# Second pass over the adjacency opened with three row blocks instead of two, in a fused two-layer graph kernel

**Profiler page.** One profiled execution on the slowest core, in us unless ns is written; L12 is line 12 of the kernel. 1 busy time (PEld: TensorE's weight loads), 2 busy tenths in 40 slices (PEclk: granted clock), 3 DMA queues, 4 the chain that ended last, 5 costly groups with the idle time before them and its releaser, 6 DMA issues.

```text
span 703.0 us, 10454 instructions
## 1 busy us (share of the span) xinstructions
PE 679.7 (97%) x3090; PEld 561.3 (80%) x3090; DVE 569.3 (81%) x1092; ACT 385.0 (55%) x502; POOL 13.8 (2%) x35
## 2 busy tenths in 40 slices
PE   4999999999999999999999999999999799999997
PEld 3887888888888888888888888888777578888885
DVE  6986669668866966886696688779999899999996
ACT  6887433642553364255336425643853477777773
POOL 0100000000000000000000000000000000000000
PEclk9999999999999999999999999999999999999999
DMA  8985452453345254334524433584796799999951
GB/s 322 398 297 185 153 177 96 169 170 124 129 149 179 90 160 175 124 137 140 189 90 153 174 125 143 193 284 147 229 373 239 258 403 397 385 405 385 383 222 30
DMA packets 47380, 150.81 MB, mean 215 GB/s; under 512 B 5072, under 2 KB 9328, under 8 KB 47360
## 3 DMA queue, kind: packets, MB, share of 16 engines
q1 hardware_dynamic: 45984, 146.30, 58.1%
q0 software_dynamic: 1376, 4.29, 1.6%
HBM read 144.27 MB, written 6.29 MB: 214 GB/s over the span
## 4 chain that ended last, share of the span: by engine, by line
PE 85%; DVE 8%; issue 3%; ACT 2%; DMA 1%; DVEq 0%; ACTq 0%
PE bank L804 26%; PE bank L806 25%; PE bank L805 25%; DVE psums L648 4%; PE bank L860 2%; PE bank L849 1%; PE bank L847 1%; PE bank L846 1%; DVE adj_lo L548 1%; PE bank L874 1%; ACT adj_hi L372 1%; DVE psums L645 1%; DMA y<-x 1%; PE bank L867 1%; DVE psums L654 0%
## 5 line engine op out<-in xcount | busy, mean ns | idle before, releaser
L548 DVE TENSOR_TENSOR adj_lo<-adj_raw,adj_hi 128x1024 fp32r<-128x1024 f32 x208 | 250.6, 1221 | 42.8 <-ACT adj_hi L372 36.3
L372 ACT ACTIVATE adj_hi<-adj_raw 128x1024 fp32r<-128x1024 f32 x160 | 168.6, 1060 | 172.7 <-PE bank L806 170.0
L804 PE MATMUL bank<-adj_hi,h_hi 128*128 128x512 f32 x512 | 203.0, 396 | 7.3 <-DVE adj_lo L548 5.8
L805 PE MATMUL bank<-adj_lo,h_hi 128*128 128x512 f32 x512 | 199.6, 390 | 0.0
L806 PE MATMUL bank<-adj_hi,h_lo 128*128 128x512 f32 x512 | 199.5, 390 | 0.0
L804 PEld LDWEIGHTS bank<-adj_hi,h_hi 128*128 128x128 f32 x512 | 96.4, 188 | 28.7 <-DVE adj_lo L548 4.4
L648 DVE SCALAR_TENSOR_TENSOR psums<-bank,node,psums 128x128 f32<-128x128 f32 x384 | 108.1, 344 | 9.9 <-PE bank L806 1.2
L806 PEld LDWEIGHTS bank<-adj_hi,h_lo 128*128 128x128 f32 x512 | 96.2, 188 | 20.3
L805 PEld LDWEIGHTS bank<-adj_lo,h_hi 128*128 128x128 f32 x512 | 96.4, 188 | 18.9
L804 PE MATMUL bank<-adj_hi,x_hi 128*128 128x512 f32 x252 | 98.2, 390 | 0.0
L806 PE MATMUL bank<-adj_hi,x_lo 128*128 128x512 f32 x252 | 98.1, 389 | 0.0
(11 more groups left out here) (96 smaller groups left out, 522.1 us busy)
## 6 DMA issues: line engine op xcount, KB each, us to landing
adj_raw<-adj_t SPq DMA_DIRECT2D x208, 512.0 KB, 4.0
more_raw<-adj_t SPq DMA_DIRECT2D x48, 512.0 KB, 6.3
y<-x SPq DMA_DIRECT2D x4, 512.0 KB, 9.2
staged<-x SPq DMA_DIRECT2D x8, 256.0 KB, 11.5
x_kept<-x_new POOLq DMA_DIRECT2D x8, 256.0 KB, 2.8
node_b_kept<-node_b_new POOLq DMA_DIRECT2D x8, 256.0 KB, 3.2
x<-x_kept SPq DMA_DIRECT2D x8, 256.0 KB, 4.0
node_b<-node_b_kept SPq DMA_DIRECT2D x8, 256.0 KB, 4.4
```

Of the source, the lines that this page charges most:

```text
L372: nc.scalar.activation(adj_hi[:, c % RING, :], adj_raw[:, c % RAW_RING, :], ACT.Copy).then_inc(hi_ready, 1)
L548: nc.vector.tensor_tensor(adj_lo[:, c % RING, :], adj_raw[:, c % RAW_RING, :] if raw is None else raw, adj_hi[:, c % RING, :].bitcast(F32) ...
L804: nc.tensor.matmul(acc, hi, right_hi, start=start, stop=False)
L805: nc.tensor.matmul(acc, hi, right_lo, start=False, stop=False)
```

**Timings so far.**

| what | before |
|---|---|
| median of 3 runs | 706.22 us |
| profiled execution, own time | 704.68 us |
| its span in the profile | 703.0 us |
| TensorE matmul busy | 679.7 us (97%) |
| VectorE busy | 569.3 us (81%) |
| ScalarE busy | 385.0 us (55%) |
| DMA moved | 150.81 MB, mean 215 GB/s |

**Reference program.**

```python
# x, x2: 4096 x 128; adj: 4096 x 4096, all float32
h = relu(layernorm(x))
o1 = adj @ h;   o1 = o1 * (2 + eps1)          # ax + (1 + eps) * ax
o2 = adj @ x2;  o2 = o2 * (2 + eps2)
for i in range(3):                            # two small MLPs, 128 x 128
    o1 = relu(o1 @ W1[i].T + b1[i]); o2 = relu(o2 @ W2[i].T + b2[i])
x = x + concat(o1, o2) @ Wm.T + bm
h = relu(layernorm(x))
node = h @ V1                                 # 4096 x 16
y = sum_k node[:, k] * (h @ V2[k])            # 16 products of 128 x 128 ("pair products")
out = x + relu(adj @ y + node @ b)
```

**Modification.** The second pass opens with 14 chunks each of blocks 0, 1 and 2 (48 steps in all with their last two chunks, 32 before); block 2 accumulates in a bank of its own. The node work of block 7 has its steps moved to later chunks, and the 16 pair banks go to 21 steps (three banks in four steps) where they took 8 (two a step). The three accumulators are copied out and turned back after the opening or in block 3, in which VectorE finishes blocks 0 and 1. In the last block of the first pass, one VectorE step (`act_lo_part`) follows the adjacency chunk instead of preceding it. In the first block, `eps_plus_2` moves from chunk 15 to chunk 9, and ScalarE's two waits behind it move past the first three chunks of block 1.

```diff
-SECOND_PASS = {"mlp": (2, 4, 6), "merge": 8, "turn": 12, "aux": 14, "pair": lambda n: 15 + n // 2}
+SECOND_PASS = {"mlp": (3, 5, 7), "merge": 9, "turn": 14, "aux": 16, "pair": lambda n: 17 + n * 4 // 3}
+OPEN = 3
...
-    opening = ([(0, c) for c in range(LATE)] + [(1, c) for c in range(LATE)]
-               + [(b, c) for c in range(LATE, CHUNKS) for b in range(2)])
-    END_OF_0 = opening.index((0, CHUNKS - 1))
+    opening = ([(b, c) for b in range(OPEN) for c in range(LATE)]
+               + [(b, c) for b in range(OPEN) for c in range(LATE, CHUNKS)])
+    OPEN_STEPS = len(opening)
+    def used_at(b, c):
+        return BLOCKS * CHUNKS + opening.index((b, c)) + 1
...
-    y_late_at = [5, 2 * LATE, 2 * LATE + 2]
+    y_late_at = [5, 2 * LATE + 2, OPEN * LATE - 1]
...
+        acc_open = [bank[0], bank[1], bank[2]]
...                                                          # ScalarE
-            sc.wait_ge(scale_ready, 1)
-            sc.wait_ge(square_lo_ready, 1)
-
...
                 if c > 0:
                     pair_hi_part(c + 1)
+            sc.wait_ge(scale_ready, 1)
+            sc.wait_ge(square_lo_ready, 1)
...
-                if at == 2 * CHUNKS - 1:
-                    take_accy(0, 0, BLOCKS * CHUNKS + END_OF_0 + 1)
+            take_accy(acc_open[0], 0, used_at(0, CHUNKS - 1))
+            for c in range(CHUNKS):
+                second_hi_part(OPEN, c)
+                if c == 1:
+                    take_accy(acc_open[1], 1, used_at(1, CHUNKS - 1))
+                if c == 3:
+                    take_accy(acc_open[2], 0, used_at(2, CHUNKS - 1))
...                                                          # VectorE
-                         (14, square_lo_part), (15, eps_plus_2),
+                         (14, square_lo_part), (9, eps_plus_2),
...
-            act_lo_part(BLOCKS - 1, 0)
...
+                if at == LAG:
+                    act_lo_part(BLOCKS - 1, 0)
...
+            for c in range(CHUNKS):
+                adj_lo_part(OPEN + BLOCKS, c, raw=long_ring(c))
+                if c == 3:
+                    finish(0, 0)
+                if c == 5:
+                    finish(1, 1)
...                                                          # TensorE
+                if c == 0 and b == BRANCHES:
+                    pe.wait_ge(node_ready, BLOCKS * 2)
-                second_pass_chunk(b, c, at, BLOCKS * CHUNKS + at)
+                second_pass_chunk(acc_open[b], c, at, BLOCKS * CHUNKS + at)
                 for step in work.get(at, []):
                     step()
-            turn_back(0, 0)
+                if at == OPEN_STEPS - 2:
+                    turn_back(0, 0)
+            turn_back(1, 1)
+            for c in range(CHUNKS):
+                second_pass_chunk(acc_y[1], c, c, (OPEN + BLOCKS) * CHUNKS + c)
+                if c == 3:
+                    turn_back(2, 0)
```

More of the change, by code:

```diff
@@ L48, in two_layer_graph_kernel @@
     LATE = CHUNKS - BLOCK // P // PER_CHUNK
-    opening = ([(0, c) for c in range(LATE)] + [(1, c) for c in range(LATE)]
-               + [(b, c) for c in range(LATE, CHUNKS) for b in range(2)])
-    END_OF_0 = opening.index((0, CHUNKS - 1))
-    kept_at = [0, 0] + [2 * g - 3 for g in range(2, BLOCKS - 1)] + [2 * LATE]
+    opening = ([(b, c) for b in range(OPEN) for c in range(LATE)]
[3 more added lines that the diff above has]
+        return BLOCKS * CHUNKS + opening.index((b, c)) + 1
+    kept_at = [0, 0] + [2 * g - 3 for g in range(2, BLOCKS - 1)] + [2 * LATE + 6]
     MORE_SLOTS_AT = SECOND_PASS["merge"] + LAG + RAW_RING
@@ L140, in long_ring_count @@
         def long_ring_count(b, c):
-            rounds = BLOCKS * CHUNKS // RAW_RING + 2 * CHUNKS // RAW_RING if c < RAW_RING else 0
-            return (b - 2 + rounds + 1) * 16
+            rounds = (BLOCKS + OPEN) * CHUNKS // RAW_RING if c < RAW_RING else 0
+            return (b - OPEN + rounds + 1) * 16
         x2_raw = staged
@@ L295, in _ @@
                     for early in range(RAW_RING, RAW_RING + 4):
-                        load_long(2, early)
+                        load_long(OPEN, early)
                 for g in range(BLOCKS):
@@ L303, in store, with second_pass_block @@
                 sp.dma_start(out_tiles[b], out_buf[parity][:]).then_inc(out_stored[parity], 16)
-            def second_pass_block(b, parity):
+            def second_pass_block(b, parity, stores):
                 for c in range(CHUNKS):
@@ L309, in second_pass_block @@
                     load_long(b, c)
-                    if c == 3:
-                        store(b - 3, 1 - parity)
+                    if c in stores:
+                        store(*stores[c])
             for c in range(RAW_RING):
-                slot_free(BLOCKS + 2, c)
-                load_long(2, c)
+                slot_free(BLOCKS + OPEN, c)
+                load_long(OPEN, c)
                 if c == 0:
@@ L320, in _ @@
                 if c % 2 == 1:
[L321 to L325, removed]
+                    load_long(OPEN, CHUNKS - 4 + c // 2)
+            second_pass_block(OPEN + 1, 0, {6: (0, 0), 8: (1, 1)})
+            for b in range(OPEN + 2, BLOCKS):
+                second_pass_block(b, b % 2, {3: (b - 3, 1 - b % 2)})
             store(BLOCKS - 3, 1)
@@ L490, in y_hi_part, with take_accy @@
                 nc.scalar.activation(y_hi[:, t, :], y[:, t, :], ACT.Copy).then_inc(y_hi_ready, 1)
-            def take_accy(b, parity, chunks):
+            def take_accy(acc, parity, chunks):
                 sc.wait_ge(chunk_used, chunks)
-                nc.scalar.activation(act_f32[:, parity, :], acc_y[parity][:], ACT.Copy).then_inc(accy_out, 1)
+                nc.scalar.activation(act_f32[:, parity, :], acc[:], ACT.Copy).then_inc(accy_out, 1)
             def first_pass_block(b, early):
@@ L519, in _ @@
             work = node_work(BLOCKS - 1, SECOND_PASS)
-            for at in range(LAG, 2 * CHUNKS):
+            for at in range(LAG, OPEN_STEPS):
                 adj_hi_part(BLOCKS, at)
@@ L533, in second_pass_block @@
                     if c == LAG - 1:
[L534 to L539, removed]
+                        take_accy(acc_y[1 - parity], 1 - parity, (b + BLOCKS) * CHUNKS)
+            with sc.Fori(0, PAIRS - 2) as pair:
+                second_pass_block(pair * 2 + 4, 0)
+                second_pass_block(pair * 2 + 5, 1)
+            take_accy(acc_y[1], 1, 2 * BLOCKS * CHUNKS)
         @block.vector
@@ L792, in second_pass_block @@
                         finish(b - 2, parity)
-            with ve.Fori(0, PAIRS - 1) as pair:
-                second_pass_block(pair * 2 + 2, 0)
-                second_pass_block(pair * 2 + 3, 1)
+            with ve.Fori(0, PAIRS - 2) as pair:
+                second_pass_block(pair * 2 + 4, 0)
+                second_pass_block(pair * 2 + 5, 1)
             finish(BLOCKS - 2, 0)
@@ L934, in _, with second_pass_chunk @@
                         step()
-            def second_pass_chunk(parity, c, at, used):
+            def second_pass_chunk(acc, c, at, used):
                 pe.wait_ge(lo_ready, used + 1)
-                times_adj(acc_y[parity], y_hi, y_lo, c, at % RING).then_inc(chunk_used, 1)
+                times_adj(acc, y_hi, y_lo, c, at % RING).then_inc(chunk_used, 1)
             def turn_back(b, parity):
                 pe.wait_ge(accy_out, b + 1)
-                pe.wait_ge(out_ready, b - parity + 1)
+                if not isinstance(b, int) or b >= 2:
+                    pe.wait_ge(out_ready, b)
                 for j in range(TILES):
@@ L954, in _ @@
                         pe.wait_ge(y_lo_ready, n + 1)
-                if c == 0:
+                if c == 0 and b < BRANCHES:
                     pe.wait_ge(act_hi_ready[b], (BLOCKS - 1) * LAYERS + 1)
-                second_pass_chunk(b, c, at, BLOCKS * CHUNKS + at)
+                if c == 0 and b == BRANCHES:
+                    pe.wait_ge(node_ready, BLOCKS * 2)
+                second_pass_chunk(acc_open[b], c, at, BLOCKS * CHUNKS + at)
                 for step in work.get(at, []):
                     step()
-            turn_back(0, 0)
+                if at == OPEN_STEPS - 2:
[5 more added lines that the diff above has]
+                    turn_back(2, 0)
             def second_pass_block(b, parity):
                 for c in range(CHUNKS):
-                    second_pass_chunk(parity, c, c, (b + BLOCKS) * CHUNKS + c)
+                    second_pass_chunk(acc_y[parity], c, c, (b + BLOCKS) * CHUNKS + c)
                     if c == 1:
                         turn_back(b - 1, 1 - parity)
-            with pe.Fori(0, PAIRS - 1) as pair:
-                second_pass_block(pair * 2 + 2, 0)
-                second_pass_block(pair * 2 + 3, 1)
+            with pe.Fori(0, PAIRS - 2) as pair:
+                second_pass_block(pair * 2 + 4, 0)
+                second_pass_block(pair * 2 + 5, 1)
             turn_back(BLOCKS - 1, 1)
```

**Effect.** Change in run time: -1.3%.

The changed kernel took 696.82 us, the median of 4 runs (696.41 to 697.11), where the kernel before took 706.26 us beside it (4 runs): ratio 0.9867, 95% interval 0.9855 to 0.9879, 9.4 us less. (One correction to the text on the change: the VectorE step `act_lo_part` that now follows a chunk stands in VectorE's first step of the opening, not in the last block of the first pass.)

The account below looks back on a forecast made before the run. TensorE was taken to bound the kernel, busy 679.7 of 703.0 us, so only its idle stretches could be won. About 3.9 us from the opening and 1.3 us from the first pass sum to 5.2 us: 701.0 us, range 698.5 to 703.5 us.

Parts of the forecast that it names:

- what bounds the stretch: Opening's pair products: a two-chunk row tile takes VectorE 7.21 us, TensorE's 24 matmuls about 5.2 us, so TensorE idles 4.4 us.
- the ring's lead: Opening's pair products: three chunks ahead (18 matmuls, 3.9 us) hide about half of the 8 us lost over four tiles.
- spreading the banks does not lighten VectorE: Opening's pair products: spreading only adds chunks between the banks, VectorE's work staying the same.
- what a chunk gives back: Opening: a chunk costs VectorE 1.15 us and TensorE 1.30 us, so 13 more steps give back 13 x 0.15 = 2 us.
- Copying the first accumulator out later: Opening, 560 to 580 us: copying behind chunks already used should remove TensorE's 1.5 us idle time.
- The earlier row factor in the first pass: Before block 1's chunks: ScalarE no longer waits for the row factor; of TensorE's idle 1.5 us, say 1.3 us goes.
- the later turn: Second pass's opening: should remove TensorE's 1.4 us wait for the layer norm before the turn.
- two finishes in block 3: Block 3: they meet a VectorE with little lead and may return about 0.8 us of the gain.
- the last pieces of `y`: Remaining waits on these pieces in the opening perhaps return 0.2 us of the gain.
- The slower case: Longer opening: transfers fall behind through the eight-slot ring, ScalarE starves, about 708 us; slower by over 0.2% had chance 0.04.

**Why the prediction was wrong: direction and mechanism right, two terms missing and one too small.**

The change made the kernel 9.4 us faster (706.26 to 696.82 us), where 5.2 us were forecast, with 2.7 to 7.7 us as the range. The main cause of the outcome is the stretch of pair products in the opening, where VectorE is the limit. With the banks of the changed kernel put back to two a step, and nothing else undone, the kernel took 702.33 us, 5.8 us more than the 696.49 us of the changed kernel beside it. In the traces 4.3 us of this are TensorE's waits in that stretch and 1.3 us are matmuls at the lower clock behind them.

**Right: what bounds the stretch.** VectorE needs 7.21 us for a row tile of pair products and two chunks and TensorE about 5.4 us (24 matmuls at 0.227 us), so TensorE idles once the ring's lead is used up. TensorE idled 4.5 us there before (530 to 560 us) and 1.1 us after (at 567 us, the end of the longer stretch). The working that was to give the 4.4 us seen before, about 8 us lost on four tiles less a lead of 3.9 us, agreed partly by luck: with 5.44 us a tile and a lead of 4.1 us it gives 3.0 us.

**Wrong: "spreading the banks does not lighten VectorE".** This is the step that failed: it does lighten VectorE. The weighed sum of one bank waits for that of the bank before it, and a step that waits for the step right in front of it started 0.2 us later than an independent one (0.82 against 0.60 us from start to start behind the first bank). With an adjacency chunk in between, that wait is filled with work. A tile's pair work fell from 4.95 to 4.5 us. With nearly the same mean spacing but the banks in twos, the pair work took 2.0 us more over four tiles, and the span 2.0 us more. The prediction took the pair work as fixed and left out this term.

**Too small: what a chunk gives back.** TensorE's chunk was put at 1.30 us, from 92 matmuls in 20 us. That window also holds four short transposes; matmuls of 512 columns start 0.227 us apart, so a chunk is 1.36 us, and VectorE gains about 0.22 us on TensorE with each chunk between banks, not 0.15 us. Over 13 chunks that is 2.9 us instead of 2.0 us. The two together, about 1.8 and 2.9 us, would be 4.7 us. Of this 3.4 us came as less idle time of TensorE (4.5 to 1.1 us), and 4.4 us by late starts, which is how much more than 0.227 us lay between one matmul's start and the next (6.0 us in all in that stretch before, 1.6 us after), since the 0.39 us shown for a matmul hide part of every stall.

**Missing: the clock behind the stall.** In a second trace of the kernel before, TensorE's granted clock fell to its lower level (1.2 GHz, 0.50 in the profile's rows) within the longest stall, of 2.65 us, and stayed there for about 3 us; six matmuls took 2.70 instead of 1.47 us, and the loss in all was 1.4 us. By their times and mean clocks, 30 of 40 runs of that kernel belong to the same group. The trace that the prediction rested on happened to show the clock at 1.00 there, and its execution (704.68 us) was 1.6 us under the median. The changed kernel has no stall over 1.1 us in the opening; its 8 runs, in two sets, lie between 696.2 and 697.1 us, all at a mean clock of at least 0.998. So the change won this too, some 1.5 us in the median. It is not the whole miss: against the runs of the kernel before without this loss (about 704.8 us) the change still won 8.0 us. The Trainium skill, "TensorE: Matmul & The Clock Gate", Part 1, says of the slow matmuls at the start of a kernel that their number varies from run to run of the same kernel; the runs here show such a variation in the middle of one, with 10 of 40 runs of the kernel before free of the loss. The same page gives 426.7 ns from start to start at the lower level, and the trace agrees (0.43 us).

**Right: the accumulator and the row factor.** Copying the first accumulator out later was forecast to be worth 1.5 us, the idle time seen; with the copy put back to its old place relative to the chunks, the changed kernel took 2.1 us more (698.57 against 696.49 us), ScalarE's wait passing through VectorE (2.5 us) to TensorE (1.6 us). The earlier row factor in the first pass, with ScalarE's waits moved behind three chunks, was forecast at 1.3 us; alone on the kernel before it gave 1.1 us (705.30 against 706.41 us).

**Half right: the later turn.** The turn (the transposes behind the layer norm) came later; its wait of 1.4 us for the layer norm went, but 0.5 us came back as a wait for `adj_lo` just behind it, so 0.9 us of idle time was won (TensorE idle from 510 to 520 us: 1.45 us before, 0.59 us after), and 0.6 us by late starts.

**Hardly happened: what was to be given back.** The prediction took off 0.8 us for two finishes in block 3 and 0.2 us for the last pieces of `y`. TensorE had no idle time from 570 to 680 us, so the 0.8 us did not come; a chunk right behind the last piece of `y` started its matmuls 0.2 us late (569 us), which may be the other. The slower case, transfers falling behind in the longer opening, showed as 1.6 us of waiting on ScalarE, with no idle time of TensorE behind it.

The sum, by late starts, between the second trace of the kernel before and the first of the changed one (spans 704.5 and 695.3 us, 9.2 us apart): pair stretch 4.4 us, clock 1.4 us, accumulator 2.0 us, later turn 0.6 us, first activations 0.9 us, together 9.3 us, with 0.1 us lost in small pieces. The 0.9 us is what arrived at the matmul behind the wait for the first activations (58.30 against 57.37 us): the wait itself fell by 1.4 us, but this execution of the changed kernel came to it 0.5 us late from the kernel's start. The runs agree roughly: undone one at a time, the spread of the banks and the later copy cost 5.8 and 2.1 us, and the row factor alone gave 1.1 us, 9.0 of the 9.4 us. The later turn and the moved first-layer steps were not run alone.

**What to carry to other kernels.**

When an engine is the limit, count its work from start to start, with the waits between its own dependent steps, and put independent work between them: here 0.2 us for each pair of banks taken apart, with nothing removed from the computation. Price a stall of TensorE by how late the next matmuls start, not by its idle time, which here was 0.27 us short, and read the granted clock within and behind it, in more than one trace if the runs fall in groups; a stall that is shortened can win more than its own length. An engine that serves two consumers should not wait for a slow one just before work that the critical engine needs next.

**What the hardware showed that was not expected.**

In one trace of the kernel before, the granted clock fell to its lower level within a stall of 2.65 us that came soon after one of 1.2 us; in another trace of the same kernel it stayed at 1.00 through the same stall (2.67 us). The times of that kernel fall in two groups whose middles are about 1.6 us apart. The clock also fell so, within a stall of 2.65 us, in the traces of two variants that kept two banks a step. Matmuls of 128x512 in this data type start 0.227 us apart at the full clock; the Trainium skill, "TensorE: Matmul & The Clock Gate", section "Wait — 56ns, not 53.3ns?", has 215.7 ns for back-to-back ones, and the traces of this kernel show 5% more.
